# Fourteen of sixteen weight-folding rounds move into the first attention, one per pair of heads

## The edit

Rounds 0 and 1 (`EARLY`) run together in the first phase, between the two batches of turned latents. Round p + 2 runs inside pair p of the first attention, for p from 0 to 13: TensorE does the query half of it into bank 6 behind entry 1 and the value half, into the same bank, behind entry 3; ScalarE copies behind entries 1 and 3, VectorE subtracts behind entries 2 and 4. There is one staging buffer for these rounds instead of four, refilled within the second head's entries. The raw ffn weights are loaded earlier.

```diff
+EARLY = 2
+LATE = NH // FOLD - EARLY
+FOLD_AT = {"pe": (1, 3), "act": (1, 3), "dve": (2, 4)}
+SUMS_BANK, FOLD_BANK = 7, 6
+EARLY_BANK = 4
 # sync
-        for u in range(2, FOLDS):
-            load_fold(u)
-        sp.wait_ge(a_ak_lo, NT)
-        sp.wait_ge(wov_folded, FOLDS)
         for dst, src in ((wb_raw, io["wb"]), (war_raw, io["war"])):
             sp.dma_start(tiles(dst, KC), by_chunk(src)).then_inc(ffn_w_loaded, 16)
+        sp.wait_ge(a_ak_lo, NT)
+        load_fold(EARLY, late, late_loaded)
         sp.dma_start(tiles(we_raw, GC), by_chunk(io["we"])).then_inc(we_loaded, 16)
...
+        def pair(b, p, first, fold):
+            n = 0
+            for e, (kind, a, _) in enumerate(ENTRIES):
                 if kind == "S":
+                    if fold and a == 1:
+                        if n == 0:
+                            sp.wait_ge(late_lo, p * 2 + 2)
+                        if n < 4:
+                            load_part(p + (EARLY + 1), n)
+                        n += 1
                     turn_parts(b, p, first, e)
 # scalar
+                if fold and e == FOLD_AT["act"][0]:
+                    act.wait_ge(late_folded, p * 2 + 1)
+                    fold_queries(p + EARLY, FOLD_BANK).then_inc(late_hi, 1)
+                if fold and e == FOLD_AT["act"][1]:
+                    act.wait_ge(late_folded, p * 2 + 2)
+                    fold_values(p + EARLY, FOLD_BANK).then_inc(late_hi, 1)
 # vector
+                if fold and e == FOLD_AT["dve"][0]:
+                    dve.wait_ge(late_hi, p * 2 + 1)
+                    fold_queries(p + EARLY, FOLD_BANK).then_inc(late_lo, 1)
+                if fold and e == FOLD_AT["dve"][1]:
+                    dve.wait_ge(late_hi, p * 2 + 2)
+                    fold_values(p + EARLY, FOLD_BANK).then_inc(late_lo, 1)
 # tensor
+            if e == HEAD_START[0] and fold:
+                pe.wait_ge(late_lo, p * 2 + 2)          # in weigh(), ahead of entry 0's
...
+                if fold and e == FOLD_AT["pe"][0]:
+                    pe.wait_ge(late_loaded, p * 64 + 64)
+                    if first:
+                        pe.wait_ge(q_copied, b * NH + 2)
+                    else:
+                        pe.wait_ge(o_ready, p * 2 + (b * NH - 1))
+                    fold_queries(late, FOLD_BANK).then_inc(late_folded, 1)
+                if fold and e == FOLD_AT["pe"][1]:
+                    pe.wait_ge(late_lo, p * 2 + 1)
+                    fold_values(late, FOLD_BANK).then_inc(late_folded, 1)
...
             query(0, FIRST_BANK[0], half_filled)
+            if b == 0:
+                pe.wait_ge(fold_lo, EARLY)
             query(1, FIRST_BANK[1])
-            if b == 0:
-                for u in range(2, FOLDS):
-                    fold(u)
             each_pair(pe, b, lambda *of: pair(b, *of))
```

More of the change, by code:

```diff
@@ L37 @@
 FOLD = 2
-FOLDS = NH // FOLD
-STAGES = 4
+EARLY = 2
+LATE = NH // FOLD - EARLY
 PROJ = QL + KL + ROPE
@@ L206, in build, with fold_staging @@
     wp_raw = akT[:, 3 * SEQ:].bitcast(F32)[:, 0:KC * PROJ]
[L210 to L217, removed]
+    def fold_staging(left, right):
+        wqn, wk, wv = carve(left, FOLD * 2 * P, FOLD * KL, FOLD * KL)
+        return tiles(wqn, FOLD), tiles(wk, FOLD), tiles(wv, FOLD), tiles(right, FOLD)
     wqp = work[:, 8 * SEQ:12 * SEQ].rearrange("p (t h c) -> p t h c", t=2, c=KL)
-    assert FREE + 2 * STAGE <= PAIRS * SEQ
+    early = [fold_staging(*carve(half, SEQ, SEQ)) for half in carve(work, *[2 * SEQ] * EARLY)]
     def of_pairs(half, first, cols):
         return halves[half][:, first * BANK:first * BANK + cols]
+    late = fold_staging(*(of_pairs(half, PAIRS - 2, SEQ) for half in range(2)))
     def pair_of_parts(half, first, n, cols):
@@ L263, in build @@
     x_loaded = [sem(f"x_loaded{g}") for g in range(NGROUP)]
-    wqp_loaded, we_loaded, wp_scaled, split_step = map(sem, (
-        "wqp_loaded", "we_loaded", "wp_scaled", "split_step"))
-    fold_loaded = [sem(f"fold_loaded{n}") for n in range(STAGES)]
+    early_loaded, late_loaded, we_loaded, wp_scaled, split_step = map(sem, (
+        "early_loaded", "late_loaded", "we_loaded", "wp_scaled", "split_step"))
     pool_step, ident_made, consts_made, eps_made, qscale_made, wp_split, ffn_w_split = map(sem, (
         "pool_step", "ident_made", "consts_made", "eps_made", "qscale_made", "wp_split", "ffn_w_split"))
-    q_folded, wov_folded, fold_hi, fold_lo, wqp_hi, wqp_lo = map(sem, (
-        "q_folded", "wov_folded", "fold_hi", "fold_lo", "wqp_hi", "wqp_lo"))
+    q_folded, wov_folded, fold_hi, fold_lo, wqp_loaded, wqp_hi, wqp_lo = map(sem, (
+        "q_folded", "wov_folded", "fold_hi", "fold_lo", "wqp_loaded", "wqp_hi", "wqp_lo"))
     a_dve, a_act, a_var, a_rstd, a_xn, a_xT, a_xT_hi, a_xT_lo = map(sem, (
@@ L286, in build @@
     parts_turned = [sem(f"parts_turned{j}") for j in range(RINGS)]
-    sums_turned, sums_hi, sums_lo = map(sem, ("sums_turned", "sums_hi", "sums_lo"))
+    sums_turned, sums_hi, sums_lo, late_folded, late_hi, late_lo = map(sem, (
+        "sums_turned", "sums_hi", "sums_lo", "late_folded", "late_hi", "late_lo"))
     weights_stored, wb_reloaded, we_reloaded = map(sem, ("weights_stored", "wb_reloaded", "we_reloaded"))
@@ L323, in each_pair @@
     def each_pair(eng, b, run):
[L325 to L328, removed]
+        run(0, True, False, b == 0)
+        plain = LATE if b == 0 else 1
+        if b == 0:
+            with eng.Fori(1, LATE) as p:
+                run(p, False, False, True)
+        if PAIRS - 1 - plain == 1:
+            run(plain, False, False, False)
+        else:
+            with eng.Fori(plain, PAIRS - 1) as p:
+                run(p, False, False, False)
+        run(PAIRS - 1, False, True, False)
     @block.sync
@@ L341, in load_x, with load_fold @@
                          .rearrange("(j p) c -> p j c", p=P)).then_inc(x_loaded[g], 16)
[L343 to L347, removed]
+        def load_fold(u, staging, loaded):
+            for dst, src in zip(staging, (io["wqn"], io["wk"], io["wv"], io["wot"])):
+                sp.dma_start(dst[:, :, :], src[:, ds(u * FOLD, FOLD), :]).then_inc(loaded, 16)
         def by_chunk(src):
@@ L359, in _ @@
         load_x(0, 1)
-        for u in range(2):
-            load_fold(u)
+        for u in range(EARLY):
+            load_fold(u, early[u], early_loaded)
         sp.dma_start(wqp[:, :, :, :], io["wqp"][:, :, :, :]).then_inc(wqp_loaded, 16)
-        for u in range(2, FOLDS):
-            load_fold(u)
-        sp.wait_ge(a_ak_lo, NT)
-        sp.wait_ge(wov_folded, FOLDS)
         for dst, src in ((wb_raw, io["wb"]), (war_raw, io["war"])):
             sp.dma_start(tiles(dst, KC), by_chunk(src)).then_inc(ffn_w_loaded, 16)
+        sp.wait_ge(a_ak_lo, NT)
+        load_fold(EARLY, late, late_loaded)
         sp.dma_start(tiles(we_raw, GC), by_chunk(io["we"])).then_inc(we_loaded, 16)
@@ L383, in turn_parts, with load_part, some_pairs @@
             sp.dma_start_transpose(turned[j][:, cols // P:, :], parts[j][:, cols:]).then_inc(parts_turned[j], 16)
-        def pair(b, p, first):
-            for e, (kind, _, _) in enumerate(ENTRIES):
+        def pair(b, p, first, fold):
+            n = 0
+            for e, (kind, a, _) in enumerate(ENTRIES):
                 if kind == "S":
+                    if fold and a == 1:
[4 more added lines that the diff above has]
+                        n += 1
                     turn_parts(b, p, first, e)
+        def load_part(u, n):
+            dst, src = tuple(zip(late, (io["wqn"], io["wk"], io["wv"], io["wot"])))[n]
+            sp.dma_start(dst[:, :, :], src[:, ds(u * FOLD, FOLD), :]).then_inc(late_loaded, 16)
         def store_weights(at, parts_):
             sp.dma_start(split_weights[:, at:at + parts_.shape[1]], parts_).then_inc(weights_stored, 16)
-        def some_pairs(b, first, end):
+        def some_pairs(b, first, end, fold):
             if end - first == 1:
-                pair(b, first, first == 0)
+                pair(b, first, first == 0, fold)
                 return
             with sp.Fori(first, end) as p:
-                pair(b, p, False)
+                pair(b, p, False, fold)
         def pairs(b):
-            some_pairs(b, 0, 1)
+            some_pairs(b, 0, 1, b == 0)
             if b:
-                some_pairs(b, 1, PAIRS)
+                some_pairs(b, 1, PAIRS, False)
                 return
-            some_pairs(b, 1, 3)
+            some_pairs(b, 1, 3, True)
             sp.wait_ge(ffn_w_split, 1 + KC)
@@ L409, in pairs @@
                 store_weights(WAR + n * WB // 2, wb_parts[n])
-            some_pairs(b, 3, 4)
+            some_pairs(b, 3, 4, True)
             sp.wait_ge(weights_stored, 3 * 16)
-            some_pairs(b, 4, 5)
+            some_pairs(b, 4, 5, True)
             sp.wait_ge(ffn_w_split, 1 + KC + GC // 2)
             store_weights(WAR + WB, we_parts[:, 0:WE // 2])
-            some_pairs(b, 5, 6)
+            some_pairs(b, 5, 6, True)
```

(110 more changed lines are left out.)

## The computation

```python
# x: (2, 1024, 512); 32 heads; nope 128, rope 64, value 128; latent rank 64, query rank 192
q = rms_norm(x @ wq_a.T, q_norm_w) @ wq_b.T            # (b, s, 32, 128 + 64)
kv = x @ wkv_a.T                                       # 64 latent columns, 64 rope columns
kv_up = rms_norm(kv_c, kv_norm_w) @ wkv_b.T            # k_nope 128 and v 128 per head
scores = (q_nope @ k_nope.T + rope(q_pe) @ rope(k_pe).T) * 192 ** -0.5
probs = softmax(causal(scores))
attn = (probs @ v) @ wo.T
x = x + layernorm(attn)
x = x + layernorm(ffn_with_16_low_rank_experts(x))     # top 2 of 16
```

## Where the time went without the edit

| what | value |
|---|---|
| time, median of three runs | 1479.07 us (1475.93 to 1479.52) |
| the profiled execution | 1473.07 us, its span 1471.2 us |
| PE, DVE, ACT, POOL busy over the span | 84%, 74%, 67%, 53% |
| one pair of heads, pairs 8 to 14 of batch 0 | 29.7 us (from one start of L503 on POOL to the second next: 412.25 to 441.96 us) |
| one pair of heads where POOL also splits ffn weights | 30.7 us (246.34 to 277.09 us) |
| ACT's three copies of one round (L674 twice, L676) | 0.37, 0.36, 0.60 us |
| DVE's three subtractions of one round (L936 twice, L938) | 0.35, 0.36, 0.69 us |

### One profiled run, no edit

How to read it: one execution, slowest core, us unless ns; L and a number is a source line. 1 busy time by engine, 2 the same in 40 slices (tenths; PEclk the granted TensorE clock), 3 DMA queues, 4 the chain that set the end, 5 groups by cost and what they waited for, 6 DMA issues and landing times.

```text
span 1471.2 us, 35638 instructions
## 1 busy us (share of the span) xinstructions
PE 1241.6 (84%) x12848; PEld 760.2 (52%) x12848; DVE 1083.6 (74%) x1826; ACT 986.5 (67%) x1901; POOL 778.5 (53%) x408
## 2 busy tenths in 40 slices
PE   6797887888888887999986788888888888799996
PEld 4344554555555554444553455555555555544553
DVE  6548888888888888245577788888888888724555
ACT  6438888888998998011125889988998999701111
POOL 2108999996777774011112777767676767301111
PEclk9759999999999999999998999999999999899999
DMA  8459988888887889500100798888888788850000
GB/s 280 147 174 192 162 185 160 184 174 162 158 163 153 163 155 154 184 1 15 71 22 15 137 157 163 162 157 159 160 156 163 153 163 155 151 177 1 15 14 29
DMA packets 631411, 196.62 MB, mean 134 GB/s; under 512 B 612800, under 2 KB 618048, under 8 KB 630464
## 3 DMA queue, kind: packets, MB, share of 16 engines
q1 hardware_dynamic: 631360, 195.94, 64.0%
HBM read 37.36 MB, written 7.50 MB: 30 GB/s over the span
## 4 chain that ended last, share of the span: by engine, by line
issue 35%; POOL 22%; DVE 16%; ACT 12%; PE 10%; SPq 3%; DMA 1%; DVEq 0%; POOLq 0%; ACTq 0%
DVE nmax L948 7%; ACT ps L714 6%; POOL work L506 5%; POOL work L504 5%; POOL work L508 4%; ACT work L721 4%; POOL work L510 3%; DVE big L988 2%; DVE work L1004 2%; PE ps L1222 2%; PE ps L1218 1%; PE ps L1256 1%; SPq L383 1%; SPq L380 1%; DVE work L968 1%
## 5 line engine op out<-in xcount | busy, mean ns | idle before, releaser
L1004 DVE SCALAR_TENSOR_TENSOR work<-ps,work 128x1024 f16<-128x1024 f32 (+1 forms) x320 | 356.2, 1113 | 100.7 <-ACT work L721 98.4
L714 ACT ACTIVATE ps<-ps,nmax 128x512 f32<-128x512 f32 (+7 forms) x512 | 365.1, 714 | 70.5 <-DVE nmax L948 67.9
L948 DVE TENSOR_REDUCE nmax<-ps 128x1 f32<-128x512 f32 (+7 forms) x512 | 367.0, 748 | 40.7 <-PE ps L1260 40.2
L1256 PE MATMUL ps<-akT,work 128*128 128x512 f16 (+3 forms) x768 | 253.3, 330 | 89.3 <-POOL work L510 56.9
L721 ACT ACTIVATE work<-ps 128x1024 f16<-128x1024 f32 (+1 forms) x320 | 300.4, 939 | 37.5 <-ACT ps L714 3.0
L1300 PE MATMUL ps<-lat,work 128*128 128x64 f16 x2304 | 237.6, 194 | 62.8 <-DVE big L988 50.3
L503 POOL TENSOR_TENSOR work<-work,sin_d 64x1024 f32<-64x1024 f32 x62 | 145.9, 2353 | 261.9 <-DVE work L968 173.5
L1300 PEld LDWEIGHTS ps<-lat,work 128*128 128x128 f16 x2304 | 209.4, 98 | 95.6 <-issue 78.5
L1259 PE MATMUL ps<-akT,work 128*128 128x512 f16 (+3 forms) x768 | 252.0, 328 | 0.0
L1260 PE MATMUL ps<-akT,work 128*128 128x512 f16 (+3 forms) x768 | 251.7, 328 | 0.0
L1302 PE MATMUL ps<-lat,work 128*128 128x64 f16 x2304 | 237.9, 194 | 0.0
(11 more groups left out here) (157 smaller groups left out, 2101.8 us busy)
## 6 DMA issues: line engine op xcount, KB each, us to landing
work<-work SPq DMA_TRANSPOSE x640, 3.2
big<-in_x SPq DMA_DIRECT2D x4, 1024.0 KB, 6.6
big<-in_wot SPq DMA_DIRECT2D x8, 512.0 KB, 4.4
work<-in_wot SPq DMA_DIRECT2D x8, 512.0 KB, 5.1
work<-in_x SPq DMA_DIRECT2D x8, 512.0 KB, 5.2
work<-split_weights SPq DMA_DIRECT2D x2, 2048.0 KB, 14.2
out<-work SPq DMA_DIRECT2D x8, 512.0 KB, 2.8
work<-split_weights SPq DMA_DIRECT2D x2, 1184.0 KB, 8.2
```

The costliest lines, as they stand in the source:

```text
L714: ins = act.activation(scores_of(e)[:, lo:hi], scores_of(e)[:, lo:hi], ACT.Exp, bias=nmax[:, k:k + 1], accum_out=rsum[:, a, i:i + 1])
L948: ins = dve.tensor_reduce(nmax[:, k:k + 1], scores_of(e)[:, lo:hi], AX_X, ALU.max, negate=True)
L1004: dve.scalar_tensor_tensor(out=parts[j][:, cols:2 * cols], in0=scores_of(e)[:, 0:cols], scalar=PSCALE, in1=parts[j][:, 0:cols], op0=ALU.mu ...
L1256: pe.matmul(out, qh[a][:, at], akT_h[:, 2, keys], start=True, stop=False)
```

## Expected

The prediction took TensorE to bound the removed block and ScalarE to be fullest in a plain pair. Sum: 1479 - 45 (block) + 1 (first phase) + 19 + 14 (pairs) + 1 (refills) = 1469 us, between 1444 and 1490.

## On the chip

Change in run time: +1.2%.

The changed kernel takes 1494.95 us (median of four, 1492.13 to 1497.43) where the kernel before takes 1477.5 us (1473.9 to 1479.52): 1.2% slower, ratio 1.012 with a 95% interval of 1.009 to 1.015. The profiled execution took 1497.43 us.

The account below looks back on a forecast made before the run.

Parts of the forecast that it names:

- The block of folding between the first queries and the scores: Between first queries and scores: a block of rounds bound by TensorE leaves the path, about 45 us off.
- the two rounds that are now in one gap of the first phase: First phase: rounds 0 and 1 stay there, both in one gap; 1 us allowed.
- The wait: In a folding pair: weighing entry 0, then the query product, waits for VectorE's value half; product some 3 us late for ScalarE.
- the price of a folding pair: Pairs 0 to 13: 2.7 us for each of seven plain pairs, 19 us; 2 us for each of the first seven, 14 us.
- 1 us for refills: Staging buffer: its refill meets a DMA share of 0.84; 1 us in all.
- The discount for the first seven pairs: First seven pairs: 2 us each instead of 2.7, as GpSimd's splitting already makes a pair 30.7 us.
- The refills were feared to fill the DMA engines: Fourteen pairs: late transposes and the chain cost 4 us each, 56 us, giving 1491 us; chance of slower by over 0.3%: 0.23.

## Review

### Why the prediction was wrong

The forecast was 1469 us, a gain of 10; the kernel became 17.5 us slower. Point by point:

- The block of folding between the first queries and the scores would give 45 us. Right in size: with the fourteen rounds left out altogether the kernel took 1429.1 us, 44.4 less than the median of the kernel before beside it (whose executions spread from 1451.8 to 1479.6 us), and in the traces the first score product began 45.6 us earlier (57.74 instead of 103.38 us). For the two rounds that are now in one gap of the first phase 1 us was allowed; the first query product began 0.45 us later (46.84 instead of 46.39 us).
- The wait was named rightly: TensorE weighs the pair's first entry, and issues the query product behind it, only when VectorE has ended the round's value half, so that the product comes too late for ScalarE. In the trace TensorE waits 3.79 us, and ScalarE stands still for 2.17 us before the query's copy, where some 3 us were forecast. **This wait is the main cause of the measured outcome**: with the query product alone put ahead of it the kernel took 1459.3 us instead of 1495.0, with the value half's copies alone one entry earlier 1459.4, and with both 1460.1. It cost 36 us, 2.5 us a pair on average.
- The failed step is the price of a folding pair, 2.7 us in seven plain pairs and 2 us in the first seven, 33 us in all, with 1 us for refills. The fourteen rounds gave back 65.9 us, 4.7 each. The price was about that of the wait alone, as if the copies, the products and the refills had found room beside it. They had not. With the wait hidden, leaving out the refills took off 8.9 us (1459.3 to 1450.4), cutting TensorE's products to two small ones a round behind that another 8.6 us (to 1441.9), and leaving out the rest of the rounds, mainly the copies on ScalarE and VectorE and their chain, the last 12.8 us (to 1429.1). The split holds for this order of leaving out; with the wait in place the refills were worth under 5 us. In a plain pair ScalarE had been busy for 26.9 of 29.7 us, and with refills and products gone the pair still took 31.1 us.
- That the wait came to about the 33 us of the forecast is in part luck. In pairs where the granted clock stays at 1.00 it cost 1.7 us (34.2 instead of 32.5 us in a plain pair), not 2.7. The rest, some 12 us (36 less fourteen times 1.7, an estimate), is about what the fallen clock accompanied, which the forecast did not have: pairs 1, 2, 3, 7 and 8 of the changed kernel, with stretches of 10 us at 0.66 to 0.83, took 12.5 us more together than five of the 34.2 us pairs.
- The discount for the first seven pairs was that GpSimd's splitting of ffn weights already made a pair 30.7 us long. It held where the clock did: pairs 4 to 6 took 34.2 us like a plain pair, so folding added 3.4 us there and 4.5 in a plain pair. It was swamped in pairs 1 to 3, which took 39.0, 37.3 and 35.5 us. Pairs 1 to 6 together took 214.4 instead of 185.1 us, 4.9 us each instead of 2.
- The refills were feared to fill the DMA engines (a share of 0.84 before) and bring the time to 1491 us. The time came out near that number, but not by that way: with the refills alone left out the kernel still took 1490.2 us. They count for more once the wait is gone, 8.9 us.
- "TensorE: Matmul & The Clock Gate" of the Trainium skill, section "Step-by-step: what each phase is for", states that the queue of TensorE can pull weight loads ahead of running products, while the products themselves stay in program order. The trace agrees: the query product, which needed nothing of the round, stood behind the wait of 3.79 us, and moving it in the program was worth as much as shortening the wait.

Not split further is what part of the last 12.8 us is the copies' time and what part the chain of waits through the one PSUM bank that both halves of a round use.

### What to carry to other kernels

Work that was moved here from a block of its own into a full software pipeline cost, per turn, the wait plus the work on the engines and the DMA, not the larger of the two; price such a move that way first. Before a wait goes into an engine's program, look at what stands behind it: an independent product that another engine needs belongs ahead of it, and here that order was worth 36 us of 66. If taking one suspect away changes nothing, look in the trace at what is waited for in its place, and take both away.

### What the runs showed of the hardware

The same wait lowered TensorE's clock in some pairs and not in others. In pair 1 TensorE stood still for 3.79 us, and the first query product behind it took 0.61 us, at the lower level; in a plain pair, at 430.84 us, the wait was the same 3.79 us, and the product took 0.38 us.

```profile
113.11 0.21 PE L1319 MATMUL ps<-lat,work 128*128 128x64 f16 x1 [3.79 <-DVE wov_l L952]
113.72 0.61 PE L1288 MATMUL ps<-akT,wq0h 128*128 128x512 f16 x1
```

Stretches of the kernel after in pairs 1, 2, 3, 7 and 8, whose mean clock lies between the two levels (1.2 and 2.4 GHz, 0.5 and 1 here); the stretches of 10 us in pairs 4 to 6 and from 370 to 530 us all show 1.00:

```profile
110.00:120.00 10.00, 6.89 (x54) 3.65 (x55) 4.89 (x7) 5.29 (x9) 1.95 (x2) 0.66 1.08 167
150.00:160.00 10.00, 9.79 (x88) 5.39 (x89) 3.71 (x4) 4.78 (x7) 3.07 (x2) 0.71 0.66 133
180.00:190.00 10.00, 5.47 (x33) 2.49 (x34) 7.92 (x11) 6.22 (x12) 8.03 (x6) 0.83 0.91 182
320.00:330.00 10.00, 6.21 (x37) 2.89 (x36) 6.03 (x8) 6.33 (x12) 2.98 (x2) 0.83 0.96 182
360.00:370.00 10.00, 8.95 (x92) 5.33 (x93) 4.83 (x7) 5.81 (x10) 2.54 (x2) 0.83 0.66 132
```

These five are the ones of pairs 1 to 13 that took longer than 34.2 us. The kernel without refills has its long pairs (35.6 to 37.0 us) at the same five places. With the query product ahead of the wait, where TensorE waited 1.4 us, nine of ten such stretches from 90 to 190 us showed 1.00 and one 0.83. So the order gave more than the 1.7 us of a plain pair where the clock had fallen; that the clock made all of this difference is not shown. The section "HAM oscillation — how this bites in real kernels" of "TensorE: Matmul & The Clock Gate" in the Trainium skill tells of a kernel in which waits between bursts of products lower the clock each time; pair 1 here agrees with it, the plain pair, with the same wait, does not.

In the kernel before, the folding block ran at 0.51 although TensorE was recorded as busy for 44.76 of its 44.80 us. TensorE had waited 2.32 us ahead of it; the block's first products still ran at the higher level, and the clock fell while TensorE was recorded as busy:

```profile
58.64 1.10 PE L1218 MATMUL ps<-big 128*128 128x64 f32 x8 [2.32 <-DVE wov_l L938]
59.67 1.90 PE L1222 MATMUL ps<-big 128*64 128x512 f32 x4
61.50 1.97 PE L1218 MATMUL ps<-big 128*128 128x64 f32 x8
```

From there on its rounds took 3.8 us each; inside the pairs the same products took 1.08 us for either half, 2.2 a round. At that rate the block's twelve rounds would be some 26 us instead of 45, an estimate: what the removal of such a block is worth hangs on the clock that it was granted.
